# Eight one-hot blocks on GpSimd in place of twelve, behind every third gather

**Trace summary.** One profiled execution on the slowest core, in us unless ns is written; L12 is line 12 of the kernel. 1 busy time (PEld: TensorE's weight loads), 2 busy tenths in 40 slices (PEclk: granted clock), 3 DMA queues, 4 the chain that ended last, 5 costly groups with the idle time before them and its releaser, 6 DMA issues.

```text
span 135.1 us, 3374 instructions; the slowest of 8 cores (130.5 to 135.1 us)
## 1 busy us (share of the span) xinstructions
PE 107.8 (80%) x1488; PEld 57.4 (42%) x1488; DVE 82.8 (61%) x86; ACT 46.7 (35%) x53; POOL 69.5 (51%) x48
## 2 busy tenths in 40 slices
PE   6403998955907999985479999999984999999692
PEld 5200452422502536532125565644543445547580
DVE  1019999798520577708606848997938669970401
ACT  3019149948407999169950011000000000002210
POOL 0519797999198968989989962343220000000000
PEclk9955589999996899999968999999997579999999
DMA  5899999999999980000000000000000000000000
GB/s 31 149 330 270 249 247 381 357 369 215 200 209 283 389 264 27 10 10 7 10 5 10 12 10 5 5 10 5 10 10 0 0 0 5 0 0 5 0 0 0
DMA packets 5846, 13.83 MB, mean 102 GB/s; under 512 B 1480, under 2 KB 2632, under 8 KB 5576
## 3 DMA queue, kind: packets, MB, share of 16 engines
q1 hardware_dynamic: 4368, 12.55, 33.5%
q0 software_dynamic: 1024, 0.53, 2.4%
q10 hardware_dynamic: 440, 0.55, 1.6%
HBM read 13.62 MB, written 0.00 MB: 101 GB/s over the span
## 4 chain that ended last, share of the span: by engine, by line
PE 39%; POOL 26%; DMA 18%; issue 11%; DVE 2%; ACT 0%; SPq 0%; POOLq 0%; DVEq 0%
POOL hot L228 17%; PE t_ps L442 12%; DMA x_rows<-in_table,index 12%; PE h_ps L491 11%; POOL x_rows L243 9%; PE picked_ps L431 8%; DMA wide<-in_pick_ids 6%; PE t_ps L565 3%; PE t_ps L446 2%; PE t_ps L528 1%; DVE u L373 1%; DVE hid L415 1%; PE t_ps L543 0%; DVE ln_rstd L411 0%; DVE hid L417 0%
## 5 line engine op out<-in xcount | busy, mean ns | idle before, releaser
L373 DVE TENSOR_TENSOR u<-t_ps,x_cols 128x1024 f32<-128x1024 f32 x50 | 58.3, 1217 | 27.6 <-PE t_ps L442 21.4
L243 POOL DMA_INDIRECT x_rows<-in_table,index x32 | 32.6, 1019 | 26.1 <-DMA x_rows<-in_table,index 14.7
L431 PE MATMUL picked_ps<-hot,tables_sb 128*32 128x256 f32 x368 | 26.3, 424 | 19.1 <-POOL hot L228 10.9
L228 POOL TENSOR_SCALAR hot<-wide,early_sb 128x1024 f32<-128x1024 int32 x12 | 36.7, 3060 | 3.5 <-DMA wide<-in_pick_ids 2.9
L442 PE MATMUL t_ps<-x_cols,w_sb 32*128 32x256 f32 x360 | 35.5, 438 | 3.2 <-DVE u L373 2.4
L442 PEld LDWEIGHTS t_ps<-x_cols,w_sb 32*128 32x128 f32 x360 | 21.8, 202 | 17.3 <-issue 10.1
L491 PE MATMUL h_ps<-u,dw 128*16 128x256 f32 x400 | 28.5, 401 | 0.0
L431 PEld LDWEIGHTS picked_ps<-hot,tables_sb 128*32 128x32 f32 x368 | 11.7, 119 | 32.3 <-POOL hot L228 14.1
L354 DVE TENSOR_SCALAR hot<-wide,early_sb 128x1024 f32<-128x1024 int32 x23 | 20.4, 962 | 5.9 <-DMA wide<-in_pick_ids 5.9
L297 ACT ACTIVATE hot<-wide,early_sb 128x1024 f32<-128x1024 int32 x19 | 21.6, 1138 | 6.9 <-DMA wide<-in_pick_ids 6.1
L300 ACT ACTIVATE hot<-hot 128x1024 f32<-128x1024 f32 x19 | 20.1, 1059 | 0.6
(11 more groups left out here) (36 smaller groups left out, 21.3 us busy)
## 6 DMA issues: line engine op xcount, KB each, us to landing
wide<-in_pick_ids SPq DMA_DIRECT2D x6, 512.0 KB, 9.3
tables_sb<-in_pick_tables SPq DMA_DIRECT2D x6, 320.0 KB
dw<-in_dense_w SPq DMA_DIRECT2D x4, 304.0 KB
w_sb<-in_w_pairs SPq DMA_DIRECT2D x1, 1216.0 KB
tables_sb<-in_pick_tables SPq DMA_DIRECT2D x4, 256.0 KB, 10.3
w_sb<-in_w_pairs SPq DMA_DIRECT2D x1, 960.0 KB
w_sb<-in_w_pairs SPq DMA_DIRECT2D x1, 704.0 KB
consts_sb<-in_consts SPq DMA_DIRECT2D x1, 562.0 KB
```

The lines of the kernel that those rows point to most:

```text
L228: nc.gpsimd.tensor_scalar(hot[:, n % HOT_RING, :], wide[:, g % WIDE_RING, :], row_of(g, v, 0), None, ALU.is_equal).then_inc(hot_pool, 1)
L243: pool.indirect_dma_start(x_rows[:, j, n, :], None, table, bass.IndirectOffsetOnAxis(ap=index[:, j, n:n + 1], axis=0),).then_inc(gathered[ ...
L373: nc.vector.tensor_tensor(u[:, n % U_RING], t_ps[:, bank:bank + 2], x.to_broadcast([128, 2, 2, PER_CORE]), ALU.mult).then_inc(u_ok, 1)
L431: last = nc.tensor.matmul(pick_ps(g)[r * EMB:(r + 1) * EMB, :], tables_sb[:, PICK_AT[g] + v, r * EMB:(r + 1) * EMB], hot[:, ring, r * PER_ ...
```

**Starting point.**

- time, median of 3 runs (lowest to highest): 137.56 us (137.25 to 138.22)
- the profiled execution's own time: 136.93 us
- its span on the slowest core (all cores): 135.1 us (130.5 to 135.1)
- busy: TensorE / VectorE / GpSimd / ScalarE: 107.8 / 82.8 / 69.5 / 46.7 us
- chain that ended last: TensorE / GpSimd / DMA: 39% / 26% / 18% of the span
- TensorE's clock in slices 31 to 33 of 40 (101.3 to 111.5 us): 0.7, 0.5, 0.7 of full
- DMA engines' busy share, first 14 slices (to 47 us) / after: mostly 0.9 or more / under 0.1

**Computes.**

```python
e = stack([tbl_f[ids[:, f]] for f in range(40)], axis=1)      # 2048 x 40 x 32, tables of 1,000 to 125,000 rows
xi, xj = e[:, idx_i, :], e[:, idx_j, :]                       # all 780 pairs of fields
t = einsum('bpe,pef->bpf', xi, W)                             # W: 780 x 32 x 32
p = einsum('bpf,bpf->bp', t, xj)
h = p @ dense_w + dense_b                                     # 780 -> 16
z = (h - mean(h)) * rsqrt(var(h) + 1e-3) * gamma + beta
h = concatenate([z, dense_ctx], axis=1)                       # 32
h = relu(h @ W_top1 + b_top1); h = relu(h @ W_top2 + b_top2)  # 512, 256
y = h @ W_top3
```

**Modification.** Blocks by maker go from V 23, A 19, L 12 to V 28, A 18, L 8. GpSimd makes one behind the 3rd, 6th, ... 24th gather, before behind the 2nd, 4th, ... 24th. The steps at which TensorE takes blocks and VectorE makes them are set anew (nine blocks are now taken ahead of step 4, and VectorE makes three there), and ScalarE's copy of a picked tile stands two block numbers later.

```diff
-MAKERS = ("VLVAVVVA", "VVVVVLAV", "AVVAVVVL",
-          "VALVVVVVVL", "AAAAAAALLL", "ALLAAAALLA")
+MAKERS = ("VAVVVVAL", "VVVVVVVA", "VVVALVAV",
+          "VLVVVVVVVA", "ALAVLAVVAL", "AAAAAALAAL")
...
-PICKED_BY = [16, 29, 36, 36, 37, 37, 45, 46, 47, 49, 49, 54, 54, 54, 54, 54, 54, 54, 54, 54, 54, 54, 54, 54, 54]
-VECTOR_AT = [0, 0, 0, 0, 0, 0, 0, 0, 0, 0, 0, 0, 0, 0, 0, 0, 1, 1, 1, 1, 1, 1, 1]
+PICKED_BY = [16, 25, 34, 34, 43, 43, 45, 50, 50, 50, 50, 54, 54, 54, 54, 54, 54, 54, 54, 54, 54, 54, 54, 54, 54]
+VECTOR_AT = [0, 0, 0, 0, 0, 0, 0, 0, 0, 0, 0, 0, 0, 0, 0, 0, 0, 1, 1, 1, 1, 1, 1, 1, 1, 4, 4, 4]
...
-                    at, odd = divmod(TURNS * j + n - 1, 2)
+                    at, odd = divmod(TURNS * j + n - 2, 3)
                     if odd == 0 and 0 <= at < len(mine):
                         hots(*mine[at])
...
-                while copied < PG and block_no(g, v) >= PICK_AT[copied + 1] + 2:
+                while copied < PG and block_no(g, v) >= PICK_AT[copied + 1] + 4:
                     cols_out(copied)
                     copied += 1
                 hots(g, v)
```

**Outcome.** New time over old: 0.9614, so faster.

| | before | after |
|---|---|---|
| time, median (lowest to highest) | 137.25 us (135.85 to 138.22, 5 runs) | 130.90 us (129.67 to 132.91, 5 runs) |
| after / before, 95% interval | | 0.9614 (0.9557 to 0.9670) |
| the profiled execution's own time | 136.93 us | 131.01 us |
| span of the slowest core | 135.1 us (core 1) | 127.8 us (core 3) |
| spans of cores 0 to 3 / 4 to 7 | 130.5 to 135.1 / 130.8 to 133.3 | 125.1 to 127.8 / 122.9 to 123.5 |

The kernel is 3.9% faster, 5.3 us by the ratio, where 11.5 us were forecast. The four cores 4 to 7 now end 4 us ahead of cores 0 to 3; before, the halves were alike. Some executions of any kernel fall into a slower state, so ratios here compare only runs without it; where no ratio is given, medians of all runs stand side by side.

The account below looks back on a forecast made before the run. GpSimd's serial queue of gathers and one-hot blocks was taken to bind where the change acts; net 7 to 8 us of waits plus stall and low clock (2.4 and about 2) gave about 11.5 off 137.56: 126.0 us, 122.0 to 131.0.

Parts of the forecast that it names:

- TensorE's stall in step 19 and the low clock behind it: Near 103 us, behind the late last gather: a stall of 2.4 us and about 2 us of low clock go nearly whole.
- the forecast of GpSimd's queue: Four blocks leave GpSimd, about 12 us; last block starts near 66 instead of 76 us, last gather near 88.
- net 7 to 8 us: TensorE loses most of its 10.9 us of waits for GpSimd's blocks, less some 3 to 4 us of new waits.
- Some 3 to 4 us: New TensorE waits for blocks now due before the fifth pair of products.
- The forecast's rival: Nine blocks before the fifth products wait for gathers and VectorE; TensorE stands about 11 us, 139.5 us; slower by over 1%: 0.03.

**Why the prediction missed by half.**

The change made the kernel 3.9% faster (137.25 to 130.90 us, ratio 0.9614, 0.9557 to 0.9670). The forecast was 126.0 us, 11.5 us off, from two terms: 7 to 8 us from shorter waits of TensorE for GpSimd's blocks, and about 4.4 us from TensorE's stall in step 19 and the low clock behind it.

**Main cause of the gain: the last gather, not the shorter waits for blocks.** Of 7.3 us between the two slowest cores' spans (135.1 and 127.8), 5.6 lie behind the start of step 11. GpSimd's last gather issues at 88.68 us instead of 98.47, so TensorE no longer stands 2.44 us in step 19, nor does its clock fall after it: the granted clock was 0.50 of full from 103.2 to 109.1 us before, and is 1.00 from 79 to 125 us now. Two runs show it by moving the last gathers and leaving the dealing of blocks as it was. With the last seven gathers of the kernel before issued three in flight, its twelve blocks untouched, cores 4 to 7 had their last gather at 85.9 to 87.1 us, took 4.8 to 4.9 us from step 18 to 20 (7.7 to 8.9 before) and ended 3.9 us earlier (medians 132.2 and 128.3). With the changed kernel's gathers from the 19th on issued one at a time, blocks and dealing untouched, step 18 to 20 took 8.6 to 9.2 us in place of 4.8 to 4.9 and the time was 135.0 us (ratio 0.9813); there step 8 to 11 was also up to 2.9 us longer. This term was right in mechanism and short by about 1 us; the forecast of GpSimd's queue held (last block near 66, last gather near 88; measured 65.75 and 88.68).

**The step that failed: "net 7 to 8 us" from TensorE's waits.** The forecast took 10.9 us of waits for GpSimd's blocks, less new waits of some 3 to 4 us. The waits named after GpSimd did shrink, from 10.9 to 4.6 us, but on the slowest core step 11 starts only 1.7 us earlier (80.2 to 78.5). One term was mis-sized and one was left out:

- *Left out: one half of the chip pays for gathers in a row.* The forecast took TensorE's speed as given while GpSimd gathers. With three gathers back to back between blocks in place of two, cores 0 to 3 need 15.9 to 16.5 us from step 4 to step 8, cores 4 to 7 need 12.5 to 13.2: some 3.5 us, and the slower half sets the time. On the slowest core the copy of the fifth picked tile starts 2.3 us after the matmuls it waits for; on core 4 at once. Shown by changing the gathers' limit alone: with the last seven gathers of the kernel before issued three in flight, step 11 to 18 took 26.8 to 27.6 us on cores 0 to 3 and 17.5 on cores 4 to 7, and the kernel became 3.7% slower (141.76 against 136.72 us). With the eight blocks behind every second gather, so that the rest of the gathers stand in a row, cores 0 to 3 took 14.5 to 17.0 us from step 8 to 11, cores 4 to 7 took 9.1 to 9.3, and the time was 140.0 us. With three gathers of the changed kernel issued one at a time, all eight cores needed 12.5 to 13.0 us from step 4 to 8.
- *Mis-sized: the wait ahead of step 4.* "Some 3 to 4 us" were allowed; TensorE stood 4.57 us there for GpSimd's fifth block (block 38) on the slowest core, 2.4 to 6.9 on six others (core 5 did not wait), and the 40 matmuls behind the stand took 112 ns each against 60 before it, some 2 us that the sum did not have. On the slowest core that makes about 6.7 us in place of 3.5. The granted clock was 1.00 of full from 41.9 to 43.9 us, 0.50 from 48.4 to 52.9, which is 1.2 of 2.4 GHz, and 1.00 again from 53 to 69. The Trainium skill, page "TensorE: Matmul & The Clock Gate", Part 1, says that the throttled state is the default and activity releases it; the trace agrees, as the clock was low after the stand and full again after these matmuls.

The middle of the forecast, 7.5 us, less these 3.5 and 3.2, leaves 0.8; measured were 1.7. On cores 4 to 7, which the gathers spare, step 11 starts at 73.6 to 74.1 us, 3.8 to 6.2 earlier than on the same cores before (77.4 to 79.8): more, and still short of 7 to 8.

**Taking the wait ahead of step 4 away alone gave nothing.** With block 38 moved to ScalarE, step 4 started at 44.2 to 48.2 us instead of 50.8 to 52.8, and the time stayed at 130.73 us. On the slowest core the last tile's ids landed at 47.9, ScalarE made four blocks from them before it copied the fifth tile, and TensorE waited 4.92 us there; and with one block fewer on GpSimd four gathers stood in a row, beside which cores 0 to 3 took 11.4 to 12.0 us from step 8 to 11 (cores 4 to 7: 9.1). With the late blocks taken ahead of step 6 instead (130.16 us) the wait moved to block 43. In the changed kernel block 43 is made by 55.5 us and ScalarE is through with its four blocks at 55.4, so on the slowest core the next delays stand right behind the first. My first theory, that the stall at step 4 had eaten the gain, fell with these two runs.

The forecast's rival, a stand of about 11 us at step 4 and 139.5 us, did not come: the longest stand there was 6.90 us. Its time does not follow from the sum either; 11 us in place of 3.5 make 133.5.

**What stays open.** Why gathers in a row slow TensorE and its signals, why on one half of the chip only, and which half: in the changed kernel's trace it is cores 0 to 3, in that of the run with three gathers spaced, made on another chip, cores 4 to 7. The changed kernel itself was not traced on that chip. Whether the number in flight or the rate of issue does it was not tried. And the two spacings that were tried did not turn the harm's removal into time: with three gathers spaced the ratio was 0.9532 (0.9413 to 0.9651), which cannot be told from 0.9614, and gathers one at a time from the 19th on cost more behind step 8 than they gave ahead of it.

**What to carry to other kernels.**

Taking work off a serial queue makes what is left in it denser: before counting the freed time as gain, ask what the queue's remaining transfers do to the other engines when they run back to back, and read it core by core, since the slowest core sets the time. When a wait is removed, list what arrives just behind it; here two more arrivals stood within 8 us behind the first (48.4 us, then 55.4 and 55.5), and removing the first left the time where it was. And see which of the queue's products the end waits for: here most of the slowest core's gain came from the last gather, behind all the blocks.

**What the runs showed of the hardware that was not expected.**

- Indirect gathers at three in flight issue every 1.25 us (eight from 77.14 to 85.95 us); one at a time about every 2.6 us. In the first form, with all eight cores at it, TensorE on four cores fell into gaps that name no releaser: on core 0 16 matmuls of 1.06 us took 4.6 us, and VectorE waited 6.77 us for a product. The other four cores, with the same gathers, showed none of it (17.5 us for the steps that took the four 26.8 to 27.6).
- A signal can come late where the matmuls are on time: the copy that waited on TensorE's count of used blocks started 2.3 us after the last matmul's recorded end, marked "remote" in the profile.
- How long TensorE had stood did not by itself tell whether its clock fell: on core 3 of the changed kernel after 4.57 us ahead of step 4 it did (granted 0.50), after 2.82 us ahead of step 6 it did not (1.00; 16 product matmuls took 1.15 us, as elsewhere); on core 0, after 2.02 us ahead of step 6 it did (0.50; 2.09 us).
